# Router logits with the gate weights stationary, in four column tiles

**Trace summary.** One profiled execution on the slowest core, in us unless ns is written; L12 is line 12 of the kernel. 1 busy time (PEld: TensorE's weight loads), 2 busy tenths in 40 slices (PEclk: granted clock), 3 DMA queues, 4 the chain that ended last, 5 costly groups with the idle time before them and its releaser, 6 DMA issues. The chain is left out here.

```text
span 1869.0 us, 37873 instructions
## 1 busy us (share of the span) xinstructions
PE 1673.6 (90%) x11396; PEld 1368.8 (73%) x11397; DVE 1136.0 (61%) x1765; ACT 678.0 (36%) x1036; POOL 709.8 (38%) x891
## 2 busy tenths in 40 slices
PE   5888999999999975679859999999999999979891
PEld 5677777777777753669747888888888888868891
DVE  4767777777667764999713444444444444437775
ACT  4556656655666553111112222222222222222110
POOL 1343433443344433089112222222222222217776
PEclk9889999999999986889979999999999999999996
DMA  4455565455445555412135455655555555539987
GB/s 179 172 195 200 207 200 209 175 196 197 173 170 197 180 210 208 156 37 91 57 119 178 172 179 186 224 185 174 174 180 173 175 190 216 189 112 327 322 255 217
DMA packets 104520, 343.81 MB, mean 184 GB/s; under 512 B 12544, under 2 KB 14592, under 8 KB 99072
## 3 DMA queue, kind: packets, MB, share of 16 engines
q1 hardware_dynamic: 77216, 211.87, 31.8%
q0 software_dynamic: 27232, 131.09, 20.9%
HBM read 610.30 MB, written 132.12 MB: 397 GB/s over the span
## 5 line engine op out<-in xcount | busy, mean ns | idle before, releaser
L63 PE MATMUL up_ps<-expert_weights,rows_t 128*128 x1728 | 468.9, 409 | 10.6 <-DMA expert_weights<-weights_low 9.5
L63 PEld LDWEIGHTS up_ps<-expert_weights,rows_t 128*128 128x128 f32 x1728 | 305.3, 190 | 65.4 <-issue 14.8
L709 DVE TENSOR_TENSOR probs<-probs,bound 128x1024 f32<-128x1024 f32 x128 | 186.6, 1498 | 101.1 <-ACT probs L538 101.0
L1345 POOL DMA_INDIRECT rows<-xn_rows,token_of_place x144 | 145.5, 1011 | 223.3 <-PE rows_ps L1381 193.5
L63 PE MATMUL down_ps<-expert_weights,hidden_t 128*128 x864 | 222.6, 393 | 1.0 <-DVE hidden_t L1495 1.0
L63 PEld LDWEIGHTS down_ps<-expert_weights,hidden_t 128*128 128x128 f32 x864 | 158.9, 187 | 41.5 <-issue 1.3
L1576 POOL DMA_INDIRECT picked_rows<-sorted_y,place_of x128 | 146.4, 1143 | 71.8 <-issue 37.8
L295 POOL TENSOR_TENSOR expert_part_low<-expert_part,expert_part_high 128x1536 fp32r<-128x1536 f32 x36 | 140.6, 3904 | 71.6 <-ACT expert_part_high L573 71.6
L1451 ACT CAST rows_t<-rows_ps 128x512 fp32r<-128x512 f32 x144 | 84.5, 587 | 220.5 <-PE rows_ps L1381 220.5
L1491 DVE TENSOR_TENSOR hidden<-up_ps,silu_g 128x256 f32<-128x256 f32 x144 | 61.1, 425 | 155.8 <-ACT silu_g L1461 155.8
L300 POOL TENSOR_TENSOR o_t<-o_all,o_t 128x256 fp32r<-128x256 f32 x64 | 47.2, 737 | 265.6 <-ACT o_t L568 265.6
(11 more groups left out here) (186 smaller groups left out, 2675.3 us busy)
## 6 DMA issues: line engine op xcount, KB each, us to landing
expert_weights<-weights_high POOLq DMA_DIRECT2D x144, 1536.0 KB
expert_weights<-weights_low POOLq DMA_DIRECT2D x144, 1536.0 KB
sorted_y<-result SPq DMA_DIRECT2D x144, 256.0 KB, 2.0
expert_part<-in_w_experts SPq DMA_DIRECT2D x36, 768.0 KB, 6.0
weights_high<-expert_part_high SPq DMA_DIRECT2D x36, 768.0 KB, 3.3
weights_low<-expert_part_low SPq DMA_DIRECT2D x36, 768.0 KB, 4.0
ctx_in<-in_ctx_t SPq DMA_DIRECT2D x16, 512.0 KB, 4.0
x_in<-in_x SPq DMA_DIRECT2D x16, 512.0 KB, 6.0
```

Of the source, the lines that this page charges most:

```text
L63: instruction = nc.tensor.matmul(out, left, right, start=(first and n == 0 and k == 0), stop=(last and n == len(pairs) - 1 and k == 2))
L709: nc.vector.tensor_tensor(x, x, allowed, ALU.min).then_inc(masked, 1)
L1345: pool.indirect_dma_start(rows[:, b % 4, :], None, xn2_rows, bass.IndirectOffsetOnAxis(ap=plan["token"][:, b:b + 1], axis=0), bounds_check ...
```

**Timings so far.**

| what | before |
|---|---|
| median of 3 runs | 1864.42 us (1863.36 to 1865.61) |
| profiled execution, its own time | 1870.67 us |
| its span | 1869.0 us |
| TensorE busy in the whole span | 1673.6 us (90%) |
| stretch 150 to 750 us (attention): TensorE busy | 550.95 of 600.00 us |
| the same stretch: ScalarE, VectorE busy | 353.36, 417.31 us |
| the same stretch: mean granted TensorE clock | 0.93 |
| one batch, from one `scores(i, 0)` (302.33 us) to the next (343.94 us) | 41.6 us |

**Computes.**

```python
def _L0_xattn_ref(iQ, iK, mask, Wq, Wkv, Wo, nbias):   # 16 heads of 32 channels
    rq = (iQ @ Wq.T).reshape(b, q, H, ADIM)
    kv = (iK @ Wkv.T).reshape(b, s, 2, H, ADIM)
    scores = jnp.einsum('bqhd,bshd->bhqs', rq, kv[:, :, 0]) / sqrt(ADIM)
    scores = jnp.where(mask[:, None, :, :], jnp.float32(-1e+32), scores)
    t = jax.nn.relu(scores + nbias[0]) ** 2
    attn = t / (t.sum(-1, keepdims=True) + IEPS)
    return jnp.einsum('bhqs,bshd->bqhd', attn, kv[:, :, 1]).reshape(b, q, 512) @ Wo.T

def _gate(x, w_gate):
    scores = jax.nn.sigmoid(x @ w_gate.T)              # the logits of the change
    ...                                                # 2 of 4 groups, then 4 of 8 experts
x = x + _L0_xattn_ref(_layernorm(x), ctx_1024, mask, Wq, Wkv, Wo, nbias)
x = x + _L0_ffn_ref(_layernorm(x), w_gate, w1_e, w3_e, w2_e, w1_s, w3_s, w2_s)
```

**Patch.** The gate weights become the stationary operand, padded with zeros to 32 columns. Each of the four chunks of 128 channels goes to a column tile of its own, and 256 tokens move, so four partial sums lie on four groups of 32 partitions of PSUM (16 experts and 16 zero rows in each). ScalarE copies them to `gate_parts`. Two matmuls with `gate_parts` stationary and `sum_pick` moving (16 columns, four ones in each) sum the chunks and turn the result to tokens on partitions. They stand behind the second query unit of the next batch. VectorE makes `sum_pick` once from the identity; the gate weights are loaded after GpSimd has cleared their tile.

```diff
--- before.py
+++ after.py
@@ -87,7 +87,9 @@
 
 
         wk, wq, wv, wo = (sb(n, [P, 2, C, D], F32R) for n in ("wk", "wq", "wv", "wo"))
-        wg = sb("wg", [P, C, 16])
+        wg = sb("wg", [P, C, HEAD_DIM])
+        sum_pick = sb("pick_expert", [P, HEADS])
+        gate_parts = sb("gate_parts", [P, S])
         ident = sb("ident", [P, P])
         ones = sb("ones", [P, HEAD_DIM])
         minus_half = sb("minus_half", [P, ST])
@@ -133,7 +135,9 @@
         xn2_kept, base_stored, xn2t_stored, part_stored = (
             sem(n) for n in ("xn2_kept", "base_stored", "xn2t_stored", "part_stored"))
 
-        zeroed, ident_ready, consts_made = (sem(n) for n in ("zeroed", "ident_ready", "consts_made"))
+        zeroed, ident_ready, consts_made, wg_zeroed, pick_ready = (
+            sem(n) for n in ("zeroed", "ident_ready", "consts_made", "wg_zeroed", "pick_ready"))
+        parts_ready, gate_summed = sem("gate_parts_ready"), sem("gate_summed")
 
         xn_turned, q_done, k_done, v_done, o_done, xn2_turned, gate_done, scores_ready, av_ready = (
             sem(n) for n in ("xn_turned", "q_done", "k_done", "v_done", "o_done", "xn2_turned", "gate_done",
@@ -218,7 +222,8 @@
             load(staged[0], T["wk"], w_low, 0, w_loaded[0])
             load(x_in[:], pick(tokens, 0), xn_ready, 0, x_loaded)
             load(staged[1], T["wq"], w_low, 0, w_loaded[1])
-            sp.dma_start(wg[:], T["wg"]).then_inc(consts_loaded, 16)
+            sp.wait_ge(wg_zeroed, 1)
+            sp.dma_start(wg[:, :, 0:HEADS], T["wg"]).then_inc(consts_loaded, 16)
             sp.dma_start(nbias[:], T["nbias"].rearrange("(a b) -> a b", a=1).to_broadcast([P, 1])).then_inc(consts_loaded, 16)
             load(staged[0], T["wv"], w_low, 1, w_loaded[2])
             load(staged[1], T["wo"], w_low, 2, w_loaded[3])
@@ -268,6 +273,7 @@
         @block.gpsimd
         def _(pool):
             nc.gpsimd.memset(ident[:], 0.0).then_inc(zeroed, 1)
+            nc.gpsimd.memset(wg[:], 0.0).then_inc(wg_zeroed, 1)
             nc.gpsimd.memset(minus_half[:], -0.5).then_inc(consts_made, 1)
             nc.gpsimd.memset(ones[:], 1.0).then_inc(consts_made, 1)
             nc.gpsimd.memset(eps[:], LN_EPS).then_inc(consts_made, 1)
@@ -444,11 +450,19 @@
                 if more:
                     at_least(pe, q_ready, 2 * (j + 2) + 1)
                 at_least(pe, gate_ready, j)
+                for c in range(C):
+                    rows = slice(HEAD_DIM * c, HEAD_DIM * (c + 1))
+                    last = nc.tensor.matmul(psum[rows, 2, 0:S], wg[:, c, :], xn2_t[:, c, :], start=True, stop=True,
+                                            tile_position=(0, HEAD_DIM * c), skip_group_check=True)
+                last.then_inc(gate_done, 1)
+
+            def gate_sum(j):
+
+                at_least(pe, parts_ready, j + 1)
                 for t in range(ST):
-                    for c in range(C):
-                        last = nc.tensor.matmul(psum[:, 2, 16 * t:16 * t + 16], xn2_t[:, c, t * P:(t + 1) * P], wg[:, c, :],
-                                                start=(c == 0), stop=(c == C - 1))
-                last.then_inc(gate_done, 1)
+                    last = nc.tensor.matmul(psum[:, 2, S + 16 * t:S + 16 * t + 16], gate_parts[:, t * P:(t + 1) * P], sum_pick[:],
+                                            start=True, stop=True)
+                last.then_inc(gate_summed, 1)
 
             def body(i, back=True, more=True):
 
@@ -476,6 +490,8 @@
                 scores(i, 3)
                 if more:
                     q_unit(n, 1)
+                if back:
+                    gate_sum(j)
                 attend(i, 2)
                 if more:
                     k_unit(n, 1)
@@ -495,6 +511,7 @@
             v_unit(0, 1)
             pe.wait_ge(consts_loaded, 16 * 2)
             pe.wait_ge(consts_made, 3)
+            pe.wait_ge(pick_ready, 1)
             pe.wait_ge(w_low, 4)
             body(0, back=False)
             body(1)
@@ -556,10 +574,14 @@
                 at_least(act, gate_done, j)
                 copy(xn2_t[:, :, t * P:(t + 1) * P], psum[:, t, :].rearrange("p (c s) -> p c s", c=C)).then_inc(xn2t_ready, 1)
 
+            def gate_parts_out(j):
+                at_least(act, gate_done, j + 1)
+                copy(gate_parts[:], psum[:, 2, 0:S]).then_inc(parts_ready, 1)
+
             def gate_out(j):
-                at_least(act, gate_done, j + 1)
+                at_least(act, gate_summed, j + 1)
                 copy(keep["logits"][:, bass.ds(j * ST, ST), :],
-                     psum[:, 2, 0:16 * ST].rearrange("p (t e) -> p t e", t=ST)).then_inc(gate_ready, 1)
+                     psum[:, 2, S:S + 16 * ST].rearrange("p (t e) -> p t e", t=ST)).then_inc(gate_ready, 1)
 
             def output_high(i, c):
                 at_least(act, o_ready, 4 * i + c + 1)
@@ -595,12 +617,14 @@
                 square(i, 2)
                 output_high(i, 1)
                 if back:
-                    gate_out(j)
+                    gate_parts_out(j)
                 relu(i, 3)
                 expert_high(nth_half(i) + 1)
                 square(i, 3)
                 if more:
                     queries_out(n, 1)
+                if back:
+                    gate_out(j)
                 output_high(i, 2)
                 if more:
                     v_out(n, 0)
@@ -638,6 +662,7 @@
             body(B - 1, more=False)
             xn2t_out(B - 1, 0)
             xn2t_out(B - 1, 1)
+            gate_parts_out(B - 1)
             gate_out(B - 1)
             for nth in range(nth_half(B), nth_half(HEADS)):
                 expert_high(nth)
@@ -754,6 +779,9 @@
                 nc.vector.tensor_tensor(w[:, 1, :, :], staged[n % 2], w[:, 0, :, :].bitcast(F32),
                                         ALU.subtract).then_inc(w_low, 1)
 
+            dve.wait_ge(ident_ready, 1)
+            nc.vector.tensor_reduce(sum_pick[:], ident[:].rearrange("p (c e) -> p e c", c=C)[:, 0:HEADS, :], AX_X,
+                                    ALU.add).then_inc(pick_ready, 1)
             weight_low(0)
             moments1(0)
             normalise1(0)
```

**Outcome.** The edit saved 0.77% of the run time.

| what | before | after |
|---|---|---|
| median | 1864.45 us (1863.36 to 1865.61, 4 runs) | 1850.32 us (1848.04 to 1851.40, 4 runs) |
| profiled execution, its own time | 1870.67 us | 1850.33 us |
| its span | 1869.0 us | 1848.7 us |
| mean of 12 batches, from gate unit to gate unit | 41.55 us (160.02 to 658.66) | 40.36 us (156.58 to 640.92) |

The change makes the kernel 14.1 us faster: ratio 0.9923, interval 0.9905 to 0.994. The forecast was 1831 us, a gain of 33 us, and the range ended at 1812 on one side and 1855 on the other. So the sign came, the time lies in the range, and the gain is less than half of what was forecast.

What follows compares the result with a forecast made beforehand. TensorE was taken to bound the attention stage. From 1864.4 us, 15 us of gate matmuls and 18 us of clock falls were subtracted, giving about 1831 us, between 1812 and 1855 us.

Steps and rivals of the forecast that it cites:

- the sign: Whole kernel: faster, with chance 0.88, against 0.06 for the same and 0.06 for slower.
- TensorE is the bound, so each microsecond that it saves counts: Attention stage: TensorE is busy 550.95 of 600 us, one batch takes 41.6 us, and there are 16 batches.
- another case: Whole kernel: if the clock falls all the same, 1850 us.
- The gate work costs 1.0 us a batch less: Gate unit on TensorE: 2.05 us becomes about 0.54 plus 0.51 us of summing matmuls, 15 us saved in all.
- The falls of the clock mostly go: Behind the gate unit: 1.5 to 2.5 us a batch gained, 1.2 counted for falls that come elsewhere, 18 us in all.
- the 0.93 of the whole stretch: Attention stage, 150 to 750 us: mean granted clock of TensorE, taken to allow a loss up to 2.9 us a batch.
- ScalarE's extra copy has slack: ScalarE: one more 128x256 copy, about 0.4 us, but the gate ends 1.5 us earlier and TensorE does not wait.
- The other stages keep their time: Routing, experts and combine: their work stays the same.
- The feared way to slower: Attention loop: fall stays, summing matmuls bring a second of 1.5 us a batch, copy delays relu 0.4 us; 1879 us, slower 0.06.

**Why the prediction was right in its sign and wrong in its size.**

**The main cause of the result.** The change took about 0.9 us of matmuls out of each batch and ended the falls of the clock, which 9 of 12 batches had. But a chain over VectorE, ScalarE and GpSimd held every batch at 40.4 us, and TensorE now waits 1.11 us in each for its end. A batch went from 41.55 us in the mean to 40.36. That floor was there before: the three batches without a fall of the clock already lasted 40.39 us, and when the chain was shortened in the kernel before (by the move on GpSimd that the next paragraph tells), such batches lasted 40.0. So the measured gain, 14.1 us, is only what the longer batches had lost to the clock; the shorter gate work bought nothing measurable. With 0.86 us of matmuls that serve nothing added to each batch, which brings the gate work back to 2.0 us, the changed kernel took 1851.3 us, against 1850.3 without them.

**"TensorE is the bound, so each microsecond that it saves counts": this is the step that failed.** TensorE was busy for 551 of 600 us, but its time was not the only ring in the loop, that is, the only closed round of work in which each part waits for the one before. The other ring runs from the output projection on TensorE over VectorE, which works from 303.25 to 321.01 us without a recorded wait, then over the high part on ScalarE, the low part and the inverse standard deviation on GpSimd, and the next mask and divide on VectorE, to the attend of the last chunk; TensorE closes it. When the inverse standard deviation was computed ahead of that low part, VectorE's wait of 2.3 us for it went, TensorE's wait of 1.11 us went, and the changed kernel fell to 1832.9 us. The same move in the kernel before gave 1861.6 us, only 2.3 us less than the 1863.9 us measured beside it. With that move made in both kernels the change is worth 28.7 us by the medians and 24 by the ratios of each to the kernel before, where 33 were forecast; 14.1 us is what the floor leaves of it.

**The time of 1850 us was also the forecast's figure for another case, and that it came is luck.** The prediction gave 1850 us for the case that the clock falls all the same and only the matmul time is saved. The opposite happened: the falls went, and the saved matmul time was hidden by the wait. That the measured time lies in the forecast range is for the same reason no support for the sum.

**"The gate work costs 1.0 us a batch less": right in size, but hidden.** The new unit takes 0.64 us (0.54 were forecast) and the summing matmuls 0.51 us (0.51). From start to start the saving is 1.89 - 0.57 - 0.44 = 0.88 us. Once the chain was shortened in both kernels, with all tiles at the same addresses, a batch without a fall took 39.22 us with the new gate work and 40.20 with the old: 0.98 us. The Trainium skill, page "TensorEngine Tiling (Array Packing)", section Instruction Overhead, says that a matmul with one moving column takes as long as one with 60. The trace agrees in that few columns save little: with a stationary operand of 128x128, a record of 16 columns took 122 ns (sixteen in 1.96 us), and one of 128 columns 136 ns (eight turning records in 1.09 us).

**"The falls of the clock mostly go": right in the loop, and close in size.** Before, the granted clock averaged 0.94 to 0.97 in stretches of the loop, and behind a gate unit it was 0.50; after, it is 0.99 to 1.00. It was not in each batch that it fell: 3 of 12 batches were free of it, and the others lasted 1.2 or 2.7 to 2.8 us longer than these. With the chain shortened in the kernel before, the mean batch was 41.2 us and a batch without a fall 40.0, so the falls cost 1.2 us a batch, as was counted. What the prediction misread is the 0.93 of the whole stretch, from which it took up to 2.9 us a batch: the clock was 0.96 from 150 to 640 us and 0.82 from 640 to 740 us, at the end of the stage, and there it stays low in the changed kernel (0.84 from 640 to 720 us). What brought the falls was not the length of the unit: with four rounds of the 256-column matmuls, 1.93 us against the old 1.96, the clock stayed at 1.00 and a batch took 40.52 us, while the kernel with the old unit, the chain shortened and the tiles at the same addresses had a fall in 6 of 12 batches. The idle time ahead of the unit was 0.5 us in both. Whether it is the narrow moving operand of the old unit or its wider stationary one, no run tells. The Trainium skill, page "TensorE: Matmul & The Clock Gate", Part 1, has the clock set by how busy the engine has been lately, with the two levels 1.2 and 2.4 GHz. The trace shows both levels. But the busy time of the profile did not tell a fall: the 2 us ahead of the unit were busy for 1.51 us where the clock fell and for 1.50 us where it did not, and the unit itself was busy throughout in both.

**"ScalarE's extra copy has slack": right.** The copy took 0.37 us. With the copy moved behind relu the kernel took 1852.1 us against 1850.3, and the wait for `o_all` was still 1.0 us. The page "TensorEngine Tiling (Array Packing)" of the Trainium skill, section PSUM Bottleneck, warns that after tiling the copy out of PSUM may become the bottleneck; in this kernel that run shows it did not. The waiting engine was VectorE, and what it waited for came from GpSimd.

**"The other stages keep their time": right.** From the end of the last gate work to the end of the kernel the two profiles take 1129.9 and 1129.8 us.

**The feared way to slower did not come.** It was that the small summing matmuls would bring a fall of their own and the copy would hold up the products. The summing matmuls (16 columns, 0.51 us, right behind a 3.1 us query unit) brought no fall.

**What to carry to other kernels.**

Before a saving on the busiest engine is multiplied by the number of turns, look for turns that already ran without the loss: if such a turn is longer than the forecast turn, another ring may set the floor. Here a wait of 0.3 us in it named what the floor hung on. In a ring over several engines look for work that stands in an engine's queue behind something it does not need; moving one such piece of work was worth some 17 us here after the change, and 2 us before it. A unit of small matmuls can cost more than its own time: here the matmuls behind it ran at the lower clock. And a mean clock over a long stretch should be split by stage before a loss per turn is taken from it.

**What the runs showed that was not expected.**

- The 256-column matmuls of the query and key units had medians of 276 to 281 ns with the old addresses of the tiles and 283 ns when only the addresses were moved. Such a unit of 24 takes 3.12 to 3.14 us at the full clock where it took 2.98 to 3.10; the 512-column ones kept 389 to 393 ns. Which operand's address does it is open.
- The column-tiled matmuls came cheap in a row: the unit took 0.64 us for one round of four matmuls and 0.43 us for each further one (1.50 us for three, 1.93 for four).
- The falls of the clock follow a pattern that differs between these kernels, one profiled execution of each: 9 of 12 batches in the kernel before, 8 of 12 with the inverse standard deviation made early, and every second one when in addition the tiles lay at the new addresses. So the time of a kernel with such falls can move for reasons that have little to do with an edit. The executions of the kernel before themselves scatter with the clock: the longest, 1874.5 us, had a mean granted clock of 0.937, and the shortest, 1856.9 us, one of 0.949. The profiled one, 6 us above its median, had 0.939.
